# AdaLN block on one core: first group's FFN moved ahead of the last queries and keys, bias preset by ScalarE, last butterfly stage loaded by DMA, last group in halves

## Chip, cores and metric

The kernel runs on one core of a Trainium2 chip. The metric is the device time of one execution in microseconds; the median of three runs is given for the kernel before, and one more execution was profiled.

## What is computed

The reference is one transformer block on an input of 4 x 1024 x 128 (fp32):

```
h = layernorm(x) * (1 + ca) + sa            # sa, ca, ga, sb, cb, gb: silu(c) @ wmod, one row of each per batch
q, k = elu(h Wq' + bq) + 1, elu(h Wk' + bk) + 1      # 16 heads of 8
v = h Wv' + bv
ctx = q (k' v) / (q . (sum k + 1e-6))       # linear attention
attn = layernorm(ctx Wd' + bd + h) * gamma + beta
x = x + ga * attn                           # |ga|, |gb| at least 0.25
h = layernorm(x) * (1 + cb) + sb
h = gelu(butterfly(h W_exp + b_exp) + up_bias)       # 9 stages over 512
y = butterfly(h) W_con + b_con + down_bias
x = x + gb * y
```

## The kernel before

The 4096 rows are cut into eight groups of 512 rows (four tiles of 128); two groups make a batch. Each engine has an order of its helper calls written out by hand; nothing but semaphores ties the engines together, so an instruction that waits holds back all that stands behind it on its engine.

Attention needs sums over a whole batch. For a group g the steps are: layer norm 1 (statistics on VectorE, scales on GpSimd `scale1`, application on ScalarE/VectorE), transposes of the tiles (`transposes1`, TensorE), `qk_product(g, 0)` and `(g, 1)`, then the elu as `clamp` (ScalarE relu), `exps` (ScalarE) and `phi` (VectorE max). `sums(g)` accumulates keys against the normalized rows into bank 6; when both groups of a batch are in, `save_g`, `kv_products`, `save_kv` and `m_product` make one 128x128 matrix of the batch. Then each group goes through `divisor` (GpSimd), `divisors` and `divide` (VectorE), `q_transposes`, `attention`, `attention_out`, `stats2`, `scale2` (GpSimd), `norm2` (ScalarE), `gated` (GpSimd), `residual` (VectorE), `scale3` (GpSimd), `norm3` (ScalarE), `transposes3`, `save_h3T`, and the FFN.

Both butterflies are folded into two dense matrices during the kernel: stage weights are loaded (`weights`), spread over partitions by small matmuls (`spread_low`, and `spread_top` for the last stage of 512 values), multiplied up on VectorE (`product_low`, `product_top`) to `r_up` and `r_dn`, and combined with W_exp and W_con (`mix...`, `w_up_product`, `q0_product`). The FFN of a group is then four products `up(g, c)` of 128x512, four `gelu(g, c)`, and sixteen 128x128 products in `down(g, 0..3)` that accumulate in one PSUM bank (`down_bank`); `final(g)` adds the bank to x and SyncE stores the group, 256 KB. `gate_w_down` scales the down weights by the batch's gate.

What lies around the change: the constant rows of a batch (`rep`: 1+ca, gate times gamma, gate times beta, gate) are on all partitions. The first comes from `silu_copies` on GpSimd, four products `ca_rows` on TensorE and `save_ca` on VectorE. The other three are columns (`columns`, GpSimd), transposed (`rows_transpose`), copied by `save_rows`, written to DRAM and read back to all partitions by SyncE. The last bias (gate times b_con + down_bias) is split in three bf16 parts, goes the same way into `fb_p`, and a matmul of 3 rows by 512 columns puts it in the down bank ahead of the first `down` product of each group (L1321). The three banks 2 to 4 serve q/k products and up products; all eight groups' q/k products are done before the first `up`. SyncE issues its loads in the order of the program and waits only ahead of the rows.

Of the kernel before, what the change touches and what calls it, by code (L numbers as in the profile page):

```python
# [10 lines left out]
BF16 = mybir.dt.bfloat16  # L11

P = 128
# [9 lines left out]
TRANSPOSES = ("n0 w n1 n2 n3 r n4 n5 q0 q1 n6 d n7 b q2 q3 f0 q4 f1 q5 f2 q6 f3 q7 f4 f5 f6 f7").split()  # L23
# [4 lines left out]
PRODUCTS = ("i0 wd i1 i2 i3 k0 m0 a0 a1 k1 q0 m1 wu a2 k2 a3 m2 k3 a4 m3 a5 a6 a7").split()  # L28


RAW = 16 * 8
# [5 lines left out]
def adaln_block_kernel(nc, x_in, Wq, bq, Wk, bk, Wv, bv, Wd, bd, gamma, beta, W_exp, b_exp, up_w, up_bias,  # L37
# [12 lines left out]
    rows_dram = nc.dram_tensor("rows_dram", [3, B, D], F32)  # L50
    fb_dram = nc.dram_tensor("fb_dram", [3, B, D], BF16)

    with ExitStack() as ctx:
# [24 lines left out]
        brow = sb("brow", [1, 3, P])  # L78
# [6 lines left out]
        fbt = sb("fbt", [P, 3, B])  # L85
        fbh = sb("fbh", [P, 3, B], BF16)
        colbuf = sb("colbuf", [P, 44])
# [11 lines left out]
        rep = sb("rep", [P, B, 4, D])  # L99
        fb_p = sb("fb_p", [3, B, D], BF16)  # L100
        ones3 = sb("ones3", [3, P], BF16)

# [61 lines left out]


        picked = act[:, 1, 0:2, :].rearrange("p c (t n) -> p (c t) n", n=P)
        hT = [hT3[:, 0, :], hT3[:, 1, :], hT3[:, 2, :], act[:, 1, 2, :]]
        f1 = wmod_s[:, 0:CH * (D + 1)].rearrange("p (c j) -> p c j", c=CH)
        sc_rep = rep[:, :, 1, :]
        rowbuf = wmod_s[0:12, 5 * D - 96:6 * D - 96]  # L170
        fb_h = wmod_s[0:44, 6 * D - 96:6 * D - 32].bitcast(BF16)

# [9 lines left out]
        raw_in = [sem(f"raw_in{i}") for i in range(2)]  # L182
        wexp_in = sem("wexp_in")
# [3 lines left out]
        fb_out = sem("fb_out")  # L187
        fb_in = sem("fb_in")
# [27 lines left out]
        col_zero = sem("col_zero")  # L216
        col_step = sem("col_step")
        fb_step = sem("fb_step")
        screp_ready = sem("screp_ready")
        rep0_mm = sem("rep0_mm")  # L220
        rep0_ready = sem("rep0_ready")
        rows_ready = sem("rows_ready")
# [4 lines left out]
        sel8_mm = [sem(f"sel8_mm{i}") for i in range(2)]  # L227
# [72 lines left out]
        def down_bank(g):  # L300
            return 7 if g < 2 else 6 + g % 2
# [11 lines left out]
        def chosen(t):  # L313
            n = 2 ** (t + 1)
            return bank[7][:, 0:512] if t == NS - 1 else bank[7][:, n - 8:2 * n - 8]

        def product(eng, i, t, to):
# [6 lines left out]
            if t < NS - 1:  # L324
# [6 lines left out]
                                     chosen(t).rearrange("p (m j o) -> p o m j", j=CH, o=2), ALU.mult)  # L331
# [4 lines left out]
        def _(sp):  # L336
# [6 lines left out]
            def weights(i, w):  # L343
# [28 lines left out]
            sp.wait_ge(rows_ready, 1)  # L372
            sp.wait_ge(tr_out, TR["r"] + 1)
            sp.dma_start(rows_dram.ap().rearrange("j b d -> (j b) d"), rowbuf[:, :]).then_inc(scratch_out, 16)
            sp.dma_start(fb_dram.ap().rearrange("j b d -> (j b) d"), fb_h[32:44, :]).then_inc(fb_out, 16)
            sp.wait_ge(scratch_out, 16)
            for b in range(B):
                sp.dma_start(rep[:, b, 1:4, :], bass.AP(tensor=rows_dram, offset=b * D,
                                                        ap=[[0, P], [B * D, 3], [1, D]])).then_inc(rep_in, 16)
            sp.wait_ge(fb_out, 16)  # L380
            sp.dma_start(fb_p[:, :, :], fb_dram.ap()).then_inc(fb_in, 16)

            for g in range(GROUPS):
# [1211 lines left out]
```

## Time and profile before

| | before |
|---|---|
| median of 3 runs | 139.08 us (139.05 to 139.84) |
| the profiled execution: its time | 140.0 us |
| its span, first to last instruction | 138.0 us |
| TensorE busy | 127.5 us (92%) |
| VectorE busy | 94.6 us (69%) |
| ScalarE busy | 96.4 us (70%) |
| GpSimd busy | 95.0 us (69%) |
| mean granted TensorE clock | 1.000 |

The span runs from the first to the last instruction; the execution's own time is 2.0 us longer. TensorE is called busy while a matmul is under way, and the ends of matmuls are modelled. The chain that ended last is followed back from the last instruction, at each step to what released it or to the instruction before it on its engine.

### The profile page before, as it was taken

The page shows a single profiled execution, that of the slowest core. Times are in us where ns is not written, and L with a number is a line of the kernel's source. Part 1 is how long each engine was busy: PE and PEld are TensorE (multiplying, and loading weights), DVE is VectorE, ACT ScalarE, POOL GpSimd, SP SyncE. Part 2 cuts the span into 40 slices and gives each one's busy share as a digit, 9 for nine tenths or more (in the row PEclk, how much of TensorE's full clock was granted, in tenths as well). Part 3 has the DMA queues.
Part 4 walks back from the last instruction along what each step waited for, and adds up shares of the span by engine and source line. Part 5 has one row for each costly group of instructions (what it writes and reads, how often), then busy time and mean ns, then how long its engine had stood idle before and what let it go on. Part 6 is the DMA issues. An engine that isn't in the chain of part 4 may idle for free.

```text
span 138.0 us, 2492 instructions
## 1 busy us (share of the span) xinstructions
PE 127.5 (92%) x744; PEld 97.4 (71%) x744; DVE 94.6 (69%) x343; ACT 96.4 (70%) x194; POOL 95.0 (69%) x143
## 2 busy tenths in 40 slices
PE   0696899999999998998999999999999999999990
PEld 0472698788788697977488496695794848759390
DVE  4869794895999999868999989693967506200102
ACT  4123769888949958998798856978786896453610
POOL 7586588635878999398999999997995792700000
PEclk9999999999999999999999999999999999999999
DMA  4798013000610000000000200200013002020202
GB/s 129 217 300 237 15 12 86 5 0 3 196 36 0 5 0 2 0 0 0 5 0 0 76 0 0 83 0 0 2 43 113 0 0 76 0 81 0 76 0 76
DMA packets 7324, 6.46 MB, mean 47 GB/s; under 512 B 2654, under 2 KB 4876, under 8 KB 7312
## 3 DMA queue, kind: packets, MB, share of 16 engines
q1 hardware_dynamic: 7160, 6.18, 14.3%
q8 instruction: 6, 0.10, 0.3%
q10 hardware_dynamic: 152, 0.13, 0.3%
q14 instruction: 6, 0.05, 0.1%
HBM read 4.21 MB, written 2.11 MB: 46 GB/s over the span
## 4 chain that ended last, share of the span: by engine, by line
PE 79%; ACT 6%; DMA 4%; SPq 4%; issue 2%; DVE 1%; ACTq 0%
PE bank L1325 22%; PE bank L1307 20%; PE bank L1187 9%; DMA q<-in_L_attn_Wd_dram 4%; PE bank L1252 4%; PE bank L1287 4%; PE bank L1199 3%; SPq L339 2%; PE bank L1279 2%; PE bank L1295 2%; PE bank L1231 2%; PE bank L1176 2%; PE bank L1321 2%; ACT e L638 2%; PE bank L1366 1%
## 5 line engine op out<-in xcount | busy, mean ns | idle before, releaser
L1325 PE MATMUL bank<-w_down_g,act 128*128 128x128 f32 x256 | 32.0, 278 | 0.0
L1325 PEld LDWEIGHTS bank<-w_down_g,act 128*128 128x128 f32 x256 | 29.9, 192 | 2.3 <-issue 1.6
L1307 PE MATMUL bank<-h3T,w_up 128*128 128x512 f32 x64 | 29.3, 593 | 0.0
L694 ACT ACTIVATE act<-bank,b_up 128x512 f32<-128x512 f32 x32 | 21.3, 681 | 7.7 <-PE bank L1307 7.7
L968 DVE TENSOR_TENSOR x<-bank,x 128x512 f32<-128x512 f32 x8 | 5.5, 686 | 21.3 <-PE bank L1325 21.3
L1307 PEld LDWEIGHTS bank<-h3T,w_up 128*128 128x128 f32 x64 | 11.3, 191 | 10.0 <-issue 10.0
L675 ACT ACTIVATE n<-x,nb,rs 128x128 f32<-128x128 f32 x32 | 13.1, 484 | 2.4 <-POOL nb L466 2.4
L415 POOL TENSOR_TENSOR n<-n,rep 128x512 f32<-128x512 f32 x8 | 10.2, 1276 | 5.3 <-PE bank L1199 5.3
L663 ACT ACTIVATE nh<-hs,nb,rs 128x128 f32<-128x128 f32 x32 | 13.1, 487 | 0.5 <-POOL nb L458 0.5
L625 ACT ACTIVATE n<-x,nb,rs 128x128 f32<-128x128 f32 x28 | 11.6, 486 | 2.4 <-POOL nb L444 2.4
L463 POOL TENSOR_TENSOR rs<-ve,power 128x4 f32<-128x4 f32 x8 | 8.8, 1097 | 6.4 <-DVE ve L964 6.2
L1187 PE MATMUL bank<-wp,hT 128*128 128x256 f32 x48 | 12.8, 393 | 0.0
L897 DVE TENSOR_TENSOR qk<-e,bank 128x512 f32<-128x512 f32 x16 | 10.2, 680 | 2.6 <-ACT e L644 2.6
L638 ACT ACTIVATE e<-bank,one 128x512 f32<-128x512 f32 x16 | 10.7, 690 | 1.7 <-PE bank L1187 1.7
L433 POOL TENSOR_TENSOR nh<-nh,rep 128x512 f32<-128x512 f32 x8 | 10.2, 1274 | 2.5 <-ACT nh L663 2.5
L421 POOL TENSOR_TENSOR x<-x,rep 128x512 f32<-128x512 f32 x8 | 10.1, 1274 | 1.0 <-DMA rep<-rows_dram 1.0
L427 POOL TENSOR_TENSOR qz<-qk,ks_rep 128x512 f32<-128x512 f32 x8 | 10.1, 1278 | 0.4 <-DVE ks_rep L908 0.4
L684 ACT ACTIVATE h3T<-bank,sbc,cb 128x512 f32<-128x512 f32 x8 | 6.2, 777 | 5.7 <-PE bank L1295 5.7
L1187 PEld LDWEIGHTS bank<-wp,hT 128*128 128x128 f32 x48 | 8.7, 198 | 1.5 <-issue 0.4
L455 POOL TENSOR_TENSOR rs<-ve,power 128x4 f32<-128x4 f32 x8 | 8.8, 1096 | 1.3 <-DVE ve L947 1.1
L440 POOL TENSOR_TENSOR rs<-ve,power 128x8 f32<-128x8 f32 (+1 forms) x5 | 7.0, 1402 | 2.9 <-DVE ve L883 2.9
L1199 PEld LDWEIGHTS bank<-qk,n 128*128 128x128 f32 x64 | 8.2, 192 | 0.8 <-DVE qk L897 0.3
(153 smaller groups left out, 257.5 us busy)
## 6 DMA issues: line engine op xcount, KB each, us to landing
x<-L_attn_input_tensor_dram SPq DMA_DIRECT2D x8, 256.0 KB, 5.2
out_dram<-x SPq DMA_DIRECT2D x8, 256.0 KB, 2.0
rep<-rows_dram SPq DMA_DIRECT2D x4, 192.0 KB, 3.3
wmod_s<-in_L_wmod_dram SPq DMA_DIRECT2D x1, 256.0 KB, 3.5
q<-in_L_ffn_W_exp_dram SPq DMA_DIRECT2D x1, 256.0 KB, 2.9
wcon_s<-in_L_ffn_W_con_dram SPq DMA_DIRECT2D x1, 256.0 KB, 2.6
wmod_s<-in_L_wmod_dram ACTq DMA_DIRECT2D x1, 128.0 KB, 2.7
q<-in_L_attn_Wq_dram SPq DMA_DIRECT2D x1, 64.0 KB, 2.5
```

The lines of the kernel that those rows point to most:

```text
L415: pool.tensor_tensor(tiles(n1, g), tiles(n1, g), per_tile(g // 2, 0), ALU.mult).then_inc(r_done, 1)
L433: pool.tensor_tensor(nh[:, g % 2, :, :], nh[:, g % 2, :, :], per_tile(g // 2, 1), ALU.mult).then_inc(gg_done, 1)
L625: ins = sc_e.activation(n1[:, s, :], x[:, s, :], ACT.Identity, bias=nb1[:, s:s + 1], scale=rs1[:, s:s + 1])
L638: sc_e.activation(e[:, i % 4, :], bank[2 + i % 3][:, :], ACT.Relu, bias=one[:, :], scale=-1.0).then_inc(below_done, 1)
L663: ins = sc_e.activation(nh[:, g % 2, t, :], hs[:, g % 2, t, :], ACT.Identity, bias=nb2[:, g % 2, t:t + 1], scale=rs2[:, g % 2, t:t + 1])
L675: ins = sc_e.activation(n3[:, g % 2, t, :], x[:, 4 * g + t, :], ACT.Identity, bias=nb3[:, g % 2, t:t + 1], scale=rs3[:, g % 2, t:t + 1])
L694: sc_e.activation(act[:, g % 2, c, :], bank[2 + u % 3][:, :], ACT.Gelu, bias=b_up[:, c:c + 1]).then_inc(gelu_done, 1)
L897: dve.tensor_tensor(qk[:, s:s + 2, :].rearrange("p t d -> p (t d)"), e[:, i % 4, :], bank[2 + i % 3][:, :], ALU.max).then_inc(phi_done, 1)
L1187: ins = pe.matmul(bank[2 + i % 3][:, t * 2 * D:(t + 1) * 2 * D], hT[g % 4][:, at:at + P], wp[:, b, 0:2 * D], start=True, stop=True)
L1199: ins = pe.matmul(bank[6][:, b * D:(b + 1) * D], n1[:, s, :], qk[:, s, D:2 * D], start=(k == 0 and t == 0), stop=(k == 1 and t == TILES - 1))
L1307: pe.matmul(bank[2 + u % 3][:, :], w_up[:, c, :], h3T[:, g % 2, :], start=True, stop=True).then_inc(up_mm, 1)
L1325: ins = pe.matmul(to[:, t * P:(t + 1) * P], act[:, g % 2, c, t * P:(t + 1) * P], w_down_g[:, g // 2, c, :], start=False, stop=(c == CH - 1 ...
```

## The change

The constant rows become five, all by one path: `ca_rows`, `save_ca` and `silu_copies` go, `columns` writes 1+ca, the two gated affine rows, the gate and the gated bias as fp32 columns without the bf16 split, and each batch's five rows are read back with one DMA of 320 KB. SyncE waits for the rows directly behind the stage weights, ahead of the last loads.

The last bias is no longer a matmul. `preset(g)` on ScalarE copies the row over the four tiles into the down bank, and the down products accumulate on it.

The last butterfly stage is read from DRAM to all partitions (`top_weights`, four DMAs of 256 KB, behind the rows); `spread_top` goes, and `product_top` reads it from SBUF.

The last group's down products go to two banks, 7 and 5, two tiles each; the halves are added and stored apart.

The orders of all four engines are rewritten. The q/k products of groups 6 and 7 come behind the first FFN's `up` products, with a load of the Exp table and a second one of the Gelu table on ScalarE. A list `CHAIN` says which of banks 2 to 4 each q/k or up product takes. `down_bank` is 7 but for groups 4 and 6.

```diff
-RAW = 16 * 8
+RAW = 16 * 7
 def down_bank(g):
-    return 7 if g < 2 else 6 + g % 2
+    return 6 if g in (4, 6) else 7
 # SyncE
-    for t in range(2, NS):
+    for t in range(2, NS - 1):
...
 weights(0, up_w)
 weights(1, down_w)
+sp.wait_ge(tr_out, TR["r"] + 1)
+sp.dma_start(rows_dram.ap().rearrange("b j d -> (b j) d"), rowbuf[:, :]).then_inc(scratch_out, 16)
+sp.wait_ge(scratch_out, 16)
+for b in range(B):
+    sp.dma_start(rep[:, b, :, :], bass.AP(tensor=rows_dram, offset=5 * b * D,
+                                          ap=[[0, P], [D, 5], [1, D]])).then_inc(rep_in, 16)
+top_weights(1, down_w)
+top_weights(0, up_w)
 sp.dma_start(wcon_s[:, :, :], W_con.rearrange("(p c) d -> p c d", c=CH)).then_inc(wcon_in, 16)
...
+def top_weights(i, w):
+    n = 2 * HID
+    for h in range(2):
+        sp.dma_start(raw[64 * h:64 * h + 64, i, n:2 * n],
+                     bass.AP(tensor=w.tensor, offset=w.offset + (NS - 1) * n + h - 1,
+                             ap=[[0, 64], [1, n]])).then_inc(top_in[i], 16)
 # GpSimd order, first part
 bias_one()
-silu_copies()
-input_scale(1)
 scale1(0); scale1(1); scale1(2)
-scale1(3); input_scale(2); input_scale(3); columns()
-attention_diagonal(); scale1(4)
-scale_r(0); scale_r(1); divisor(0); divisor(1); scale_r(2)
-add_beta(0); add_beta(1); add_beta(2); scale2(0)
-scale_r(3); divisor(2); divisor(3); gated(0)
-mix1(0, q1); scale2(1); mix1(1, q2); mixed1(); scale3(0)
+columns(); input_scale(1); input_scale(2); input_scale(3)
+scale1(3); scale1(4); attention_diagonal()
+add_beta(0); divisor(0); divisor(1); add_beta(1)
+scale_r(0); add_beta(2); scale_r(1); scale_r(2); divisor(2)
+scale2(0); divisor(3); scale_r(3); gated(0)
+scale2(1); mix1(0, q1); mix1(1, q2); gated(1); scale3(0)
...
 # ScalarE
+def preset(g):
+    sc_e.wait_ge(rep_in, 16 * B)
+    if g == 0:
+        sc_e.wait_ge(prod_step[1], NS - 3)
+    else:
+        before = [f for f in range(g) if down_bank(f) == down_bank(g)]
+        if before:
+            sc_e.wait_ge(out_done, before[-1] + 1)
+        else:
+            sc_e.wait_ge(gT_ready, B)
...
+    sc_e.copy(bank[down_bank(g)][:, :].rearrange("p (t d) -> p t d", t=TILES),
+              per_tile(g // 2, 4)).then_inc(preset_done, 1)
 # VectorE
 def product_top(i, to):
-    dve.wait_ge(sel8_mm[i], 1)
+    dve.wait_ge(top_in[i], 32)
 # TensorE
 def down(g, c):
     if c == 0:
         pe.wait_ge(wdg_done, g // 2 + 1)
-        (waits for the bank, by group)
-        pe.matmul(to[:, :], ones3[:, :], fb_p[:, g // 2:g // 2 + 1, :].to_broadcast([3, TILES, D]),
-                  start=True, stop=False, skip_group_check=True)
+        pe.wait_ge(preset_done, g + 1)
 # TensorE order around the first FFN, after the change
+qk_product(5, 0); qk_product(5, 1); q_transposes(3); attention(2); sums(4)
+transposes3(0); attention(3); sums(5)
+up(0, 0); up(0, 1); kv_products(2); up(0, 2); up(0, 3)
+m_product(2); qk_product(6, 0); qk_product(6, 1)
+down(0, 0); down(0, 1); down(0, 2); down(0, 3)
+q_transposes(4); transposes3(1); qk_product(7, 0); qk_product(7, 1)
+q_transposes(5); attention(4); sums(6); up(1, 0); attention(5)
+up(1, 1); up(1, 2); up(1, 3); sums(7); down(1, 0)
...
```

At the start of TensorE's order `qk_product(0, 0)`, `(0, 1)` and `(1, 0)` now stand directly behind `wd_transpose`; before, `input_weights(1)`, `first_transposes` and `ca_rows` stood there. ScalarE's order has `preset(1)` behind `gelu(1, 0)`, `preset(2)` behind `gelu(2, 1)`, `preset(3)` and `preset(4)` behind `gelu(3, 2)`, `preset(5)` ahead of `gelu(4, 0)`, `preset(6)` ahead of and `preset(7)` behind `gelu(6, 0)`. VectorE's order around the first FFN has `residual(0)` ahead of `phi(4)`, `residual(1)` ahead of `phi(5)`, and `phi(6)`, `final(0)` and `phi(7)` behind `divide(5)`. The layer norm of groups 4 to 7, the transposes and the combination of weights move with the rest.

## Rows read from the trace of the kernel before

**Rows 1.** Windows: stretch, its length, busy time of each engine, granted clock, DMA share, GB/s.

```profile
20.00:54.10 34.10, 33.93 (x219) 28.36 (x217) 28.87 (x80) 28.61 (x57) 25.60 (x36) 1.00 0.13 34
54.10:65.35 11.25, 10.30 (x69) 8.80 (x70) 8.94 (x29) 10.69 (x19) 8.60 (x9) 1.00 0.00 0
65.35:134.83 69.48, 69.44 (x413) 50.20 (x411) 40.57 (x141) 48.53 (x98) 46.95 (x61) 1.00 0.07 28
134.83:138.00 3.17, 0.00 (x0) 0.00 (x0) 0.69 (x1) 0.00 (x0) 0.00 (x0) 1.00 0.22 83
```

**Rows 2.** Chain that ended last, in order of time: start, us, what.

```profile
16.85 1.71 PE bank L1366 x8
...
37.13 1.09 PE bank L1252 x2
...
42.92 0.89 PE bank L1199 x8
...
45.32 0.87 PE bank L1187 x4
...
72.86 0.44 PE bank L1295 x4
...
78.95 0.32 PE bank L1321
79.27 2.88 PE bank L1325 x24
...
82.58 0.89 PE bank L1325 x8
```

**Rows 3.** Timeline of VectorE: gate, first `phi`, end of `stats2(0)`; start, us, line, instruction.

```profile
17.19 0.17 DVE L1031 SCALAR_TENSOR_TENSOR gate<-gsign,gabs 128x8 f32<-128x8 f32 x1
...
23.02 1.28 DVE L897 TENSOR_TENSOR qk<-e,bank 128x512 f32<-128x512 f32 x2 [1.85 <-ACT e L644]
...
43.49 0.17 DVE L947 TENSOR_SCALAR ve<-mv 128x4 f32<-128x4 f32 x1
```

**Rows 4.** Timeline of SyncE: second stage weights, rows out, rows back.

```profile
16.90 4.56 SPq L349 DMA_DIRECT2D raw<-_L_ffn_down_weights_dram  x7
...
32.67 0.32 SPq L374 DMA_DIRECT2D rows_dram<-wmod_s  x1
...
33.97 1.97 SPq L378 DMA_DIRECT2D rep<-rows_dram  x4
```

**Rows 5.** Timeline of GpSimd between the rows' landing and `scale3(0)`.

```profile
39.51 3.75 POOL L421 TENSOR_TENSOR x<-x,rep 128x512 f32<-128x512 f32 x3 [1.01 <-DMA rep<-rows_dram]
43.73 1.02 POOL L455 TENSOR_TENSOR rs<-ve,power 128x4 f32<-128x4 f32 x1 [0.48 <-DVE ve L947]
...
45.37 1.28 POOL L415 TENSOR_TENSOR n<-n,rep 128x512 f32<-128x512 f32 x1
...
50.30 1.06 POOL L522 TENSOR_TENSOR q<-q,raw 128x512 f32<-128x512 f32 x1
...
57.80 1.04 POOL L463 TENSOR_TENSOR rs<-ve,power 128x4 f32<-128x4 f32 x1 [2.26 <-DVE ve L964]
...
59.29 2.05 POOL L531 TENSOR_TENSOR q<-q,raw 128x512 f32<-128x512 f32 x2
```

**Rows 6.** Timeline of ScalarE around the first `norm3` and the load of the Gelu table.

```profile
59.51 1.64 ACT L675 ACTIVATE n<-x,nb,rs 128x128 f32<-128x128 f32 x4
...
61.76 1.06 ACT L644 ACTIVATE e<-e 128x1024 f32<-128x1024 f32 x1
62.84 1.28 ACT L742 ACT_TABLE_LOAD   x1
64.14 0.78 ACT L684 ACTIVATE h3T<-bank,sbc,cb 128x512 f32<-128x512 f32 x1
```

**Rows 7.** Groups by line: a PSUM copy on ScalarE; and, forms apart, 256 columns on VectorE.

```profile
L632 ACT COPY hT<-bank 128x512 f32<-128x512 f32 x6 | 3.5, 580 | 1.0 <-PE bank L1176 1.0
...
L325 DVE TENSOR_TENSOR n<-n,bank 128x256 f32<-128x256 f32 x2 | 0.8, 422 | 0.1
```

More of the change, by code:

```diff
@@ L595, in _ @@
             add_beta(4)
+            divisor(6)
+            divisor(7)
+            add_beta(5)
+            scale2(5)
             gated(4)
-            scale2(5)
-            add_beta(5)
             gated(5)
             scale3(4)
-            scale_r(6)
+            gate_w_down(2)
             scale3(5)
@@ L777, in _ @@
             save_qT(0)
+            norm1(5, 0)
+            clamp(4, 0)
+            save_g(1)
+            preset(0)
+            norm1(6, 0)
             save_qT(1)
-            clamp(4, 0)
             clamp(4, 1)
             norm1(7, 0)
-            save_g(1)
+            save_rT()
+            save_n1T(5)
+            norm2(0)
+            save_n1T(6)
+            save_q0()
+            save_n1T(7)
+            save_m(1)
             exps(4)
-            save_n1T(6)
-            save_rT()
+            norm2(1)
@@ L804, in _ @@
-            clamp(7, 1)
-            exps(7)
-            gelu_table()
-            save_h3T(0)
-            save_g(3)
+            save_qT(3)
+            save_h3T(0)
+            gelu_table(0)
+            save_g(2)
+            norm3(1)
             gelu(0, 0)
             gelu(0, 1)
-            save_m(2)
-            norm2(2)
             gelu(0, 2)
             gelu(0, 3)
-            norm3(1)
+            exp_table()
+            clamp(6, 0)
+            clamp(6, 1)
+            save_m(2)
@@ L816, in _ @@
+            exps(6)
+            norm2(2)
+            norm2(3)
             save_qT(4)
+            clamp(7, 0)
+            clamp(7, 1)
             save_h3T(1)
-            norm2(3)
+            save_qT(5)
+            exps(7)
+            gelu_table(1)
             gelu(1, 0)
+            preset(1)
             gelu(1, 1)
             gelu(1, 2)
+            gelu(1, 3)
             norm3(2)
-            gelu(1, 3)
-            save_qT(5)
+            save_g(3)
             save_h3T(2)
-            save_m(3)
+            norm3(3)
@@ L841, in _ @@
[L841 removed]
             norm3(5)
             save_h3T(4)
+            save_h3T(5)
+            preset(5)
             gelu(4, 0)
+            gelu(4, 1)
             norm2(6)
[L846 removed]
             gelu(4, 2)
[L848 removed]
+            norm2(7)
             gelu(4, 3)
[L850 removed]
             gelu(5, 0)
@@ L1143, in _ @@
             divide(6)
-            residual(3)
-            final(1)
             divide(7)
-            attention_out(5)
-            stats2(5)
+            final(2)
             residual(4)
@@ L1177, in transposes1, with chain @@
                 ins.then_inc(tr_mm, 1)
+            def chain(name):
+                i = AT[name]
+                if i >= 3:
+                    last = CHAIN[i - 3]
+                    g, part = int(last[1]), int(last[3])
+                    if last[0] == "Q":
+                        pe.wait_ge(phi_done, 2 * g + part + 1)
+                    else:
+                        pe.wait_ge(gelu_done, CH * g + part + 1)
+                return bank[2 + i % 3]
             def qk_product(g, h):
@@ L1360, in modulation2 @@
                 ins.then_inc(mod4_mm, 1)
-            def ca_rows():
-                pe.wait_ge(screp_ready, 1)
-                pe.wait_ge(brep_ready, 1)
-                for b in range(B):
-                    ins = pe.matmul(bank[6][:, b * D:(b + 1) * D], sc_rep[:, b, :], wmod_s[:, D:2 * D], start=True,
-                                    stop=True)
-                ins.then_inc(rep0_mm, 1)
             def first_transposes():
@@ L1493, in _ @@
             down(0, 2)
+            down(0, 3)
             q_transposes(4)
             transposes3(1)
-            down(0, 3)
+            qk_product(7, 0)
+            qk_product(7, 1)
+            q_transposes(5)
             attention(4)
+            sums(6)
             up(1, 0)
+            attention(5)
             up(1, 1)
@@ L1507, in _ @@
             down(1, 3)
-            m_product(3)
+            kv_products(3)
             up(2, 0)
@@ L1511, in _ @@
             up(2, 2)
-            q_transposes(6)
-            attention(5)
             up(2, 3)
+            transposes3(3)
             down(2, 0)
```

496 lines of the change are left out of this document (232 added, 264 removed).

## The prediction

> **What bounds the kernel now.** I read the shares of the engines first, then the windows, then the chain of waits, then each engine's timeline. The shares say TensorE; the windows say where. From 65.35 us, the first `up` product, to 134.83 TensorE is busy for 69.44 of 69.48 us [rows 1]: whatever leaves this stretch comes off the end, if the other engines keep up, and they have room (VectorE 40.57, ScalarE 48.53, GpSimd 46.95 us busy). From 20 to 54.1 it is busy for 33.93 of 34.10 us, but here the others are near full too (VectorE 28.87, ScalarE 28.61), and from 54.1 to 65.35 ScalarE with 10.69 of 11.25 us is fuller than TensorE with 10.30 [rows 1]. So before the first FFN TensorE is only one of several limits, and work taken off it there counts only until the next one shows. Behind TensorE's last product lie 3.17 us: one addition on VectorE, 0.69 us, and the last store.
>
> **Part 1, work that leaves TensorE.** In the chain a bias matmul takes 0.32 us, and the 24 `down` matmuls behind it 2.88 us where three times a later `down` would be 3 x 0.89 = 2.67 [rows 2]: 0.53 us a group, 8 x 0.53 = 4.2 us, all in the saturated stretch. The two `spread_top` give 2 x 1.09 = 2.2 us and `ca_rows` 1.71 us [rows 2] (at full rate, 8 x 0.11 = 0.9, as `sums` has it): 3.1 to 3.9 us in the early part.
>
> **Part 2, how early the first `up` can start.** Its inputs go through `norm3(0)`. I follow the new orders by hand, with the durations of the rows.
>
> *Start.* The gate is ready at 17.19 + 0.17 = 17.4 us on VectorE [rows 3]; in the new order one `stats1` block still stands ahead of it, so I keep 17.0 to 17.4. `columns` (five short operations, about 1.2 us) now waits for it on GpSimd with `input_scale(1)` queued behind, so TensorE, in order at `rows_transpose` and `input_weights(1)`, waits till about 18.5. That wait costs little, since the three q/k products ahead of it now run from about 14.7, and `exps(0)` ends at 19.8: the first `phi` starts at 19.9 instead of 23.02 [rows 3].
>
> *Rows.* SyncE's eight DMAs of the second stage weights end at 16.90 + 4.56 = 21.5; one fewer in each set at 4.56/7 = 0.65 makes 20.2, later than the rows' copy at 18.8, so the queue sets it. Before, the rows went out at 32.67, the reads were issued from 33.97 and GpSimd got them at 39.51 [rows 4, 5]: 5.5 us for 4 x 192 KB. Now 4 x 320 KB are issued from 21.5. Bounds: the same 5.5 us, or all of it in proportion, 5.5 x 5/3 = 9.2. Latency doesn't scale, so I take 6.9: rows at 28.4 us, eleven earlier than before.
>
> *GpSimd.* A 512-column product takes a start-to-start 3.75/3 = 1.25 us, a `scale2` 45.37 - 43.73 = 1.64 and a `scale3` 59.29 - 57.80 = 1.49 (I take 1.5 for each), a `mix` 1.06 [rows 5]. From the rows to the end of `scale3(0)` the new order has 13 products, 3 scales and 2 mixes: 16.2 + 4.5 + 2.1 = 22.8 us, so 51.2 at the earliest. But `scale2(0)` needs `stats2(0)`, and VectorE's order from `phi(0)` to its end adds up to 20.4 us (before, with other work between, it was 43.66 - 23.02 = 20.6 [rows 3]); with about 0.9 us of waiting for `exps` this is 41.2. From there GpSimd has 1.5 + 1.25 + 1.25, a wait of 0.8 for `norm2(0)`, 1.25 + 1.5 + 2.1 + 1.25 + 1.5: 53.7 us. `norm3(0)` takes 1.64 [rows 6]: 55.4, where the kernel before had 61.15. TensorE then has `transposes3(0)`, `attention(3)` and `sums(5)`, 0.44 + 0.97 + 0.89, with a short wait for the copy of group 3's queries: the first `up` at 58.0 us instead of 65.35. TensorE itself has only about 33 us of work between 18.7 and there, so it idles for some 6 us: the 3 to 4 us taken off it in part 1 are not gained a second time.
>
> The loads of the last stage (four DMAs of 256 KB behind the rows, some 4 us by the same rate) land near 32.5; `product_top` comes on VectorE near 41, and `q0_product` on TensorE near 45. Hidden; were that cover gone, `r_dn` and with it `w_up` would wait.
>
> **Part 3, what is left from the first `up`.** 69.48 us before, less the eight biases, 4.2, plus what now stands behind it: `qk_product` of groups 6 and 7, 4 x 0.87; `sums(6)` and `(7)`, 2 x 0.89; `kv_products(2)` and `m_product(2)`, 0.9 [rows 2]: 69.5 - 4.2 + 6.1 = 71.4 us. Does it stay full? ScalarE gains two table loads at 1.28 us each [rows 6] and eight presets. A copy of 512 columns out of PSUM takes 0.58 us [rows 7]; into PSUM from SBUF no row shows it, so I bound it by nothing below and by the 0.78 us of the 128x512 activation with column operands [rows 6] above, and take the 0.58 of the nearest row: 4.6 us, 0 to 6.2. Rows 1 leave ScalarE 69.48 - 48.53 = 21 us of room, of which these 7.2 and the moved `clamp` and `exps` of two groups (some 4.5) take half. In order, `gelu(0, 0)` waits behind the table and `norm3(1)` until 60.0; `up(0, 3)` needs its bank at 61.0, so it doesn't stall. `gate_w_down(0)`, four GpSimd operations behind `scale3(1)`, ends at 61.5, and `down(0, 0)` comes at 64.0. The presets wait for `final` of the group before in bank 7, with a gelu queued behind them; the tightest is group 2: `down(1, 3)` ends at 82.0, `final(1)` at 82.7, `preset(2)` at 85.9 behind `gelu(2, 1)`, and TensorE comes to `down(2, 0)` at 86.3. Only `up(5, 1)` waits, about 0.5 us, for a gelu queued behind `norm2(6)`. TensorE ends at 58.0 + 71.4 + 0.5 = 129.9 instead of 134.83.
>
> On the table loads a page speaks against the change. Here the last `exps` ends at 62.82, the load starts at 62.84, and the next activation starts at 64.14, 0.02 us behind its end [rows 6]: 1.28 us a load and nothing beside. The Trainium skill (ScalarE: Activation LUTs, What ACT_TABLE_LOAD costs) counts a drain of about 1.38 us to every switch as well, some 2.66 us in all. By that two more loads would be 5.3 us and not 2.6; the rows don't bear it out.
>
> **Part 4, the tail.** The last addition covers 256 columns, 0.42 us by the row of that width [rows 7], against 0.69. A store of half the size saves nothing to 0.2 us. Tail 3.17 - 0.27 - 0.05 = 2.85.
>
> **Sum.** Span 129.9 + 2.85 = 132.8; with the 2.0 us around it 134.8 against the profiled execution's 140.0. The median of the runs lies 0.9 us below that execution, so 133.9 us.
>
> **Rivals.**
> - *TensorE stays as full before the first FFN as it is now.* For it: it does so today with the same engines [rows 1], and my replay adds up whole durations where neighbours overlap by some hundredths. Then the first `up` comes at 18.7 + 33 = about 52 to 54 us, and the end 4 to 6 us sooner: 128 to 130 us. Against it: the two chains in part 2. 0.20.
> - *The gain is eaten behind the first `up`.* Seven of eight groups' presets hang on `final` of an earlier group, through VectorE and ScalarE in order, and seven groups share one bank. If VectorE's `final(g)` comes 2 us late for three or four groups (it stands behind `residual` and `stats2`, which hang on GpSimd), each is a TensorE stall of 1 to 1.5 us behind its preset: 3 to 6 us, 137 to 140 us. For it: GpSimd is the fullest of the helpers early in that stretch. Against: 21 us of room. 0.17.
> - *A table load costs a drain* in this order, between the groups' gelu and `clamp`: twice 1.4 us in ScalarE where `gelu(1, 0)` at 75 sets `up(1, 3)` at once: 2.8 us, 136.7 us. 0.03.
> - *The rows come late, slower than before.* GpSimd's first operation behind `attention_diagonal` is now `add_beta(0)`, which waits for the rows, and `divisor(0)`, on which `divide(0)` and all attention hangs, is queued behind it; before, the divisors stood ahead. From rows to first `up` is at least 22.8 + 1.64 + 2.3 = 26.7 us. The end is the same as before when the first `up` is at 134.83 - 71.9 = 62.9, so when rows land at 36.2; above 37.6 it is slower by 1%. Rows at 39.5, as now, give 66.2 + 71.9 + 2.85 + 2.0 - 0.9 = 142.1 us. It takes 11 us more than I have for the queue, through `columns` or the DMA with 1.3 MB. 0.10.
> - My forecast: 0.50.
>
> **How the numbers follow.** About 1% (1.4 us) is what a measurement can tell from no change. Faster by over 1% (below 137.7) are the forecast, the first and third rivals and a third of the second: 0.79. Within 1%: two thirds of the second, 0.11. Slower: 0.10. The range leaves out the late rows, the upper half of the second rival, and the fullest cases of the first: 129.8 to 137.8.
>
> **What would show it.** First `phi` near 19.9 us; GpSimd's first `add_beta` released by the rows' DMA at 28 to 29; idle pieces on TensorE between 19 and 58 of about 6 us together, released by `tr_out` copies and `divide`; `norm3(0)` near 53.8; the first `up` near 58; TensorE full from there to about 130; presets of about 0.6 us; no gap behind a table load. I am wrong if the first `up` is outside 55 to 61, or TensorE idles over 2 us behind it.

## The result and the profile after

The changed kernel took 138.26 us (median of 20 executions, 136.13 to 140.02) and the kernel before 139.74 (20 executions, 138.19 to 140.57). The ratio is 0.985, with an interval of 0.981 to 0.989: faster by 1.5% (by the medians 1.1%, or 1.5 us), where I had forecast 133.9 us and, at the most, 137.8. A ratio, here and below, leaves out the executions more than 1.5% above the fastest of their kernel, here 11 of the changed kernel's 20, and the medians don't.

The profiled execution took 137.16 us, with a span of 135.4. Shares of the engines in it, by the page:

```profile
span 135.4 us, 2454 instructions
PE 118.9 (88%) x724; PEld 94.3 (70%) x724; DVE 95.1 (70%) x342; ACT 102.6 (76%) x204; POOL 94.3 (70%) x133
```

Its windows (length; then busy time and instructions of TensorE, its weight loads, VectorE, ScalarE, GpSimd; granted clock, DMA share, GB/s):

```profile
20.00:54.00 34.00, 28.37 (x188) 24.29 (x187) 30.29 (x87) 27.87 (x59) 26.95 (x33) 1.00 0.30 80
54.00:60.00 6.00, 4.24 (x35) 3.70 (x34) 5.60 (x15) 5.32 (x11) 5.84 (x7) 1.00 0.00 0
60.86:132.62 71.76, 71.76 (x446) 55.40 (x444) 43.05 (x147) 59.02 (x116) 48.97 (x61) 1.00 0.07 27
```

From the first `up` on, TensorE is never idle, as in [rows 1]. Between 20 and 54 us it had 34.00 - 28.37 = 5.6 us of idle pieces where [rows 1] had 0.17. From 54 us to the first `up` another 1.8 us went, 6.00 - 4.24. What TensorE waited for, over the whole execution (total, times, longest, us; the last of them lies ahead of 20 us):

```profile
PE bank L1327 <- DVE qn L958: 3.2, 4, 1.0
PE bank L1242 <- ACT w_down_g L633: 1.0, 1, 1.0
PE bank L1301 <- ACT q L756: 1.0, 1, 1.0
PE bank L1343 <- ACT b_raw L752: 0.8, 1, 0.8
PE bank L1418 <- POOL colbuf L513: 0.7, 1, 0.7
```

The first of them is `divide`, on which `q_transposes` hangs, and `divide` hangs on GpSimd, which was waiting itself. GpSimd's timeline (start, length, line, operation, the idle time before it and what ended that):

```profile
30.70 1.28 POOL L431 TENSOR_TENSOR x<-x,rep 128x512 f32<-128x512 f32 x1 [4.92 <-DMA rep<-rows_dram]
```

`add_beta(0)` waited 4.92 us for the rows and started at 30.70, not 28.4. The chain that ended last goes from the rows through the `divisor(0)` queued behind it (`qz`) to VectorE's `divisors(0)` (`den`):

```profile
24.07 6.47 DMA rep<-rows_dram
31.93 1.29 POOL qz L437
33.25 0.70 DVE den L949
```

VectorE's timeline has the wait that this makes:

```profile
33.25 0.69 DVE L949 TENSOR_REDUCE den<-qz 128x64 f32<-128x512 f32 x1 [1.91 <-POOL qz L437]
```

SyncE's queue shows what went out behind the rows:

```profile
22.18 2.32 SPq L383 DMA_DIRECT2D rep<-rows_dram  x4
24.54 1.19 SPq L359 DMA_DIRECT2D raw<-_L_ffn_down_weights_dram  x2
25.77 1.23 SPq L359 DMA_DIRECT2D raw<-in_L_ffn_up_weights_dram  x2
```

The four reads of the rows were issued from 22.18 to 24.50, and 0.04 us later came the four loads of the last stage, 1 MB, and from 27.04 on W_con, 256 KB.

### The profile page after: what moved, and what is told of

Its sections match the earlier page's. It is cut to its first block, busy times and chain, and to the rows that moved or that the text cites. A ratio compares the mean times of both kernels' runs of the same rounds, so it can differ in the third digit from the quotient of the medians.

```text
span 135.4 us, 2454 instructions
## 1 busy us (share of the span) xinstructions
PE 118.9 (88%) x724; PEld 94.3 (70%) x724; DVE 95.1 (70%) x342; ACT 102.6 (76%) x204; POOL 94.3 (70%) x133
## 4 chain that ended last, share of the span: by engine, by line
PE 56%; POOL 13%; DMA 10%; DVE 9%; issue 5%; SPq 4%; ACT 1%; POOLq 0%; DVEq 0%; ACTq 0%
PE bank L1364 21%; PE bank L1352 20%; DMA rep<-rows_dram 5%; DMA x<-L_attn_input_tensor_dram 4%; PE bank L1335 3%; PE bank L1343 3%; PE bank L1242 3%; POOL rs L465 2%; PE bank L1253 2%; DVE qn L958 2%; POOL qz L437 2%; POOL nh L443 2%; POOL q L524 2%; SPq L383 1%; PE bank L1327 1%
## 5 line engine op out<-in xcount | busy, mean ns | idle before, releaser
L1364 PE MATMUL bank<-w_down_g,act 128*128 128x128 f32 x256 | 30.7, 275 | 0.0
L1352 PE MATMUL bank<-h3T,w_up 128*128 128x512 f32 x64 | 29.8, 593 | 0.0
L1016 DVE TENSOR_TENSOR x<-bank,x 128x512 f32<-128x512 f32 x7 | 4.8, 692 | 15.5 <-PE bank L1364 15.4
L1242 PE MATMUL bank<-wp,hT 128*128 128x256 f32 x48 | 11.8, 387 | 0.0
L465 POOL TENSOR_TENSOR rs<-ve,power 128x4 f32<-128x4 f32 x8 | 9.6, 1202 | 1.0 <-DVE ve L981 0.9
L473 POOL TENSOR_TENSOR rs<-ve,power 128x4 f32<-128x4 f32 x8 | 9.1, 1141 | 1.2 <-DVE ve L998 1.1
L1335 PEld LDWEIGHTS bank<-m_mat,qT 128*128 128x128 f32 x64 | 7.8, 191 | 1.4 <-issue 1.2
```

Source lines behind the costliest of these rows:

```text
L465: pool.tensor_tensor(rs2[:, k, :], ve2[:, k, :], power[:, 0:TILES], ALU.pow).then_inc(rs2_done, 1)
L1242: ins = pe.matmul(to[:, t * 2 * D:(t + 1) * 2 * D], hT[g % 4][:, at:at + P], wp[:, b, 0:2 * D], start=True, stop=True)
L1335: ins = pe.matmul(bank[5][:, t * P:(t + 1) * P], qT[:, g % 2, t * P:(t + 1) * P], m_mat[:, g // 2, :], start=(t == 0), stop=True, skip_gro ...
L1352: pe.matmul(chain(f"U{g}.{c}")[:, :], w_up[:, c, :], h3T[:, g % 2, :], start=True, stop=True).then_inc(up_mm, 1)
L1364: ins = pe.matmul(to[:, t * P:(t + 1) * P], act[:, g % 2, c, t * P:(t + 1) * P], w_down_g[:, g // 2, c, :], start=False, stop=(c == CH - 1 ...
```

## The experiments

Each kernel was run five rounds beside the kernel before. "The clock" is the granted clock of TensorE, as a mean over an execution: 1.000 is the full 2.4 GHz, and a window with 0.50 is one at 1.2 GHz.

**The changed kernel once more.**

> The changed kernel again, to have its granted clock and spans beside the kernel before on one chip. Theory A (clock): the idle pieces that TensorE now has before the first up let the granted clock fall in part of the executions, so most runs show a mean clock below 1.000 (0.975 to 0.99) and those are 1 to 3 us longer, while the kernel before shows 1.000 in nearly all. Rival (the rows are all of it): the clock has nothing to do with the order; both kernels show the same mix of clocks. In both the ratio to before is 0.98 to 0.99.

137.94 us (136.76 to 139.50), ratio 0.9885 [0.984, 0.993]. The clock, 1.000 in the first profiled execution, was below 0.99 in five of these six, and in 17 of the 20 of the result; the three at 1.000 took 136.13, 136.13 and 137.16 us, the 17 took 136.94 to 140.02. The profiled one took 138.67 us, its clock 0.988. Its windows:

```profile
34.00:36.00 2.00, 1.23 (x8) 0.68 (x6) 1.75 (x3) 0.27 (x1) 2.00 (x3) 1.00 0.21 44
36.00:38.00 2.00, 0.80 (x4) 0.81 (x5) 2.00 (x3) 0.00 (x0) 2.00 (x2) 0.65 0.00 0
38.00:40.00 2.00, 2.00 (x11) 2.00 (x10) 1.86 (x7) 1.65 (x5) 2.00 (x3) 0.50 0.00 0
40.00:42.00 2.00, 1.86 (x17) 1.67 (x15) 1.42 (x4) 1.15 (x4) 1.98 (x2) 1.00 0.00 0
```

And TensorE's timeline there:

```profile
37.20 1.11 PE L1327 MATMUL bank<-ident,qn 128*128 128x128 f32 x4 [1.97 <-DVE qn L958]
38.10 1.92 PE L1253 MATMUL bank<-qk,n 128*128 128x128 f32 x8
40.80 1.06 PE L1253 MATMUL bank<-qk,n 128*128 128x128 f32 x8
```

The rows landed later still, `add_beta(0)` at 31.64. TensorE then was idle for 1.97 us ahead of `q_transposes(0)`, the clock fell to half, and eight products of `sums` took 1.92 us, against 1.06 for eight of them at full rate a little later. The first `up` started at 62.3. The executions that weren't profiled show only their mean clock, not where it fell. So there were two candidates: the rows that land late, and the clock that falls behind idle pieces.

**The rows alone on the queue.** The last stage's loads wait till the rows have landed.

> Edit: SyncE waits for the rows' landing before it issues the loads of the last stage, so the rows have the DMA engines to themselves. Theory B (the 1 MB behind them shares the engines with the rows): rows at 28.2 to 28.8 us instead of 30.7, first up near 58.5 instead of 60.9, time 2 to 2.5 us below the changed kernel (ratio to before 0.965 to 0.972). Rival (the rows' own 1.3 MB set it): rows stay at 30 or later, last stage lands 3 to 4 us later but still ahead of VectorE's use at 43.3, time as the changed kernel.

```
             top_weights(1, down_w)   # ahead of it:
+            sp.wait_ge(rep_in, 16 * B)
```

136.04 us (135.35 to 136.46), ratio 0.9755 [0.972, 0.979]: 2 us less than the changed kernel. GpSimd:

```profile
28.57 1.28 POOL L432 TENSOR_TENSOR x<-x,rep 128x512 f32<-128x512 f32 x1 [2.75 <-DMA rep<-rows_dram]
```

28.57, where I had forecast 28.4. The reads were issued at 22.17, as before; what had gone was the megabyte behind them, and W_con, which the same wait holds back. From 28 to 30 us the DMA engines (their share is the last but one figure) were full in the changed kernel and nearly idle here:

```profile
28.00:30.00 2.00, 0.98 (x10) 0.74 (x8) 1.70 (x8) 1.97 (x4) 0.00 (x0) 1.00 1.02 234
28.00:30.00 2.00, 0.99 (x10) 0.75 (x7) 1.67 (x8) 1.97 (x4) 1.43 (x2) 1.00 0.04 10
```

The first `up` came at 59.9, and that with the clock at 0.50 from 50 to 52 us. Five of the six had the clock at 0.998 or more, where the changed kernel had four of 26; so the 2 us are the rows and the clock together.

**The same, and the divisors ahead of the rows' addition.**

> Edit: as the one before, and divisor(0) and (1) ahead of add_beta(0) on GpSimd, so that they no longer wait for the rows. Theory (the queue behind the rows' wait is what delays the first divide): first divisor at 28.3 us, divide(0) no longer late, stats2(0) ends near 40 instead of 43.4, first up 57 to 58, time 3 us below the changed kernel. Rival (the two chains, VectorE's and GpSimd's, are full anyway): no better than the rows alone, first up near 58.5.

```
-            add_beta(0)
             divisor(0)
             divisor(1)
+            add_beta(0)
```

136.08 us (135.07 to 137.26), ratio 0.9737 [0.970, 0.977]. By clock the six fall apart: 135.07 and 135.28 at 0.997 and 0.999, 136.00 to 137.26 for the four at 0.987. The first `up` came at 59.0 in the profiled one, at 0.999. The median is that of the rows alone: moving the divisors bought nothing clear, where I had expected another microsecond. GpSimd waits now for the sums of the keys, no longer for the rows, and starts at 28.64 where it started at 28.57:

```profile
28.64 2.50 POOL L438 TENSOR_TENSOR qz<-qk,ks_rep 128x512 f32<-128x512 f32 x2 [2.64 <-DVE ks_rep L943]
```

**The idle pieces filled.** On top of that, 20 products of the identity with itself, read by nobody, at seven places of TensorE's order where it had waited; they lie in the gaps and feed nothing.

> Edit on the kernel with the rows alone and the divisors first: products of the identity with itself, 0.22 us each, whose results are never read, stand in TensorE's order ahead of six waits between 29 and 57 us (4, 2, 2, 5, 4 and 3 of them), to fill the idle pieces. Nothing of the real work is less. Theory (idle pieces let the clock fall, and that costs time): granted clock 1.000 in the profile from 30 to 60 us, runs closer together, median 0.5 to 1 us lower than without them (136.1), so 135 to 135.5. Rival (the clock doesn't matter, since TensorE waits there anyway): time the same or up to 1 us longer by products that end late.

```
+            def fill(name, n):
+                to = chain(name)
+                for _ in range(n):
+                    pe.matmul(to[:, 0:P], ident[:, :], ident[:, :], start=True, stop=True)
...
+            fill('Q3.0', 4)
...
```

135.17 us, and all six within 135.11 to 135.25; ratio 0.9681 [0.963, 0.973]. The clock was 1.000 in four and 0.997 in two. It computes the whole result and beats both kernels, the one before by 4.5 us. A window of it:

```profile
50.00:60.00 10.00, 9.79 (x72) 8.69 (x71) 9.40 (x26) 9.28 (x20) 9.68 (x13) 1.00 0.00 0
```

TensorE is busy for 9.79 of 10 us here; the same window of the kernel without the filler had 8.23, and of the changed kernel 8.04. The first `up` stays where it was, at 58.9, and the time is that of the two unfilled executions in which the clock had held (135.07 and 135.28): the filler shortens nothing, it only removes the executions in which the clock fell, 0.9 us of the median, and with them the spread of 2 us.

**The same filler in the changed kernel**, its rows left late.

> Edit on the changed kernel itself, rows and order of GpSimd as they are: only the same unread products stand in TensorE's gaps between 29 and 60 us. Theory (a large share of what the changed kernel lost against the forecast is clock, not waiting): granted clock 0.997 or more in most executions, median 136.5 to 137 instead of 138.1, and the spread of 3 us falls to under 1.5. Rival (the clock follows the late rows, whose gap of 1 to 2 us at q_transposes(0) isn't filled): clock 0.975 to 0.988 in half the runs, time as before.

138.09 us (137.12 to 139.72), ratio 0.987 [0.980, 0.993], the clock still at 0.975 to 0.988 in three of six. With later rows the gaps lie elsewhere, and this filler leaves 0.46, 0.63 and 0.68 us open at `q_transposes(0)`, `kv_products` and `q_transposes(1)`. The first `up` came at 61.2.

**More filler in the changed kernel**, 33 products at eleven places, these among them.

> Edit on the changed kernel: as the first filled version, and unread products also at the gap that the late rows make at q_transposes(0) (5), at kv_products(1) (2), q_transposes(1) (3), and one or two more at three others. The rows stay late. Theory (the clock follows the gaps, and the changed kernel's time is rows 2.3 us late plus the clock): granted clock 0.996 or more in all runs, time 137.0 to 137.5 with a spread under 0.7 us; what is left to the filled kernel with timely rows (135.17) is then the rows' own 1.9 to 2.3 us. Rival (late rows and the clock are not separable, or filling costs as much as it saves): 138 or more, clock still 0.975 to 0.988 in half the runs.

137.59 us, ratio 0.9815 [0.975, 0.988]. Now the clock held in all six, at 0.997 to 1.000, and they still took from 136.45 to 139.66. So the clock isn't the whole of the changed kernel's loss, nor of its spread. Nor did the filler pay here: the four unfilled executions of the changed kernel with the clock at 0.998 or more took 136.13 to 137.16 us, the three such of the kernel with less filler 137.12 to 137.57. Whether the filler costs something beside late rows, or these four had rows that landed early, no run separates. GpSimd in the profiled one (137.61 us):

```profile
31.16 1.27 POOL L431 TENSOR_TENSOR x<-x,rep 128x512 f32<-128x512 f32 x1 [5.39 <-DMA rep<-rows_dram]
```

In the five profiled executions that issue the loads right behind the rows (the fifth is that of the bias matmul, below), `add_beta(0)` started at 30.11, 30.70, 30.79, 31.16 and 31.64. I take this to vary further in the executions that weren't profiled, and to be the spread; against it, the earliest of the five has its first `up` at 61.2, no sooner than the others (60.9, 61.8, 61.3 and 62.3), and none of the long ones (139.4 and above) of the changed kernel or of the filled ones was profiled, so it stays an inference.

**Only the biases by ScalarE.** The kernel before, with its orders and its two `spread_top`; the bias as a further row of `rep`, copied into the bank behind `gelu(g, 0)`, no bias matmul.

> The kernel before with one part of the change alone: the last bias as a fifth constant row and ScalarE's preset instead of the bias matmul, all other orders as before. Forecast's part 1: 8 x 0.53 = 4.2 us leave TensorE's full stretch, ScalarE has room, so the time falls by 3.5 to 4.5 us and may come out below the changed kernel. Rival (presets stall the down products in ScalarE's order, or the first down waits for another engine): 0 to 1.5 us.

```
-            sp.dma_start(fb_dram.ap().rearrange("j b d -> (j b) d"), fb_h[32:44, :]).then_inc(fb_out, 16)
...
-                sp.dma_start(rep[:, b, 1:4, :], bass.AP(tensor=rows_dram, offset=b * D,
-                                                        ap=[[0, P], [B * D, 3], [1, D]])).then_inc(rep_in, 16)
+                sp.dma_start(rep[:, b, 1:5, :], bass.AP(tensor=rows_dram, offset=b * D,
+                                                        ap=[[0, P], [B * D, 4], [1, D]])).then_inc(rep_in, 16)
```

137.21 us (136.21 to 137.82), ratio 0.984 [0.981, 0.988]: as much as the whole change. From the first `up` to TensorE's end it took 67.1 us (64.08 to 131.15), not the 69.5 less 4.2 = 65.3 of my term. Part of the rest is a wait for ScalarE's copy:

```profile
119.20 1.13 PE L1308 MATMUL bank<-w_down_g,act 128*128 128x128 f32 x8 [0.70 <-ACT bank L678]
```

**A bias matmul back in the changed kernel.** Three rows of zeros in bf16, added to each group's bank on top of the presets.

> Edit on the changed kernel: the bias matmul of 3 rows by 512 columns stands again ahead of each group's down products, with zeros, on top of the preset. It measures what the removed matmul is worth where TensorE is full. Forecast's step: 8 x 0.53 = 4.2 us longer than the changed kernel. Rival: it hides in the pipeline between weight load and matmul, and is worth 8 x 0.32 = 2.6 us or less.

```
+                    pe.wait_ge(z3_ready, 1)
+                    pe.matmul(to[:, :], z3[:, 0, :], z3[:, :, :].to_broadcast([3, TILES, D]), start=False, stop=False,
+                              skip_group_check=True)
```

142.09 us (139.44 to 143.48), against 138.26 and 137.94: 3.8 to 4.2 us for eight. The clock was below 0.99 in nine of the twelve, nearly as often as in the changed kernel; the three at 0.999 or more took 139.44 to 140.06, against 136.13 to 137.16 for the four of the changed kernel at 0.998 or more, 3.5 us by their medians. In its profile the stretch from the first `up` is 75.75 us (61.75 to 137.50) against 71.76, so 4.0, or 0.50 a group. The end of its chain of waits shows the small matmul again ahead of its group's `down` products:

```profile
133.40 0.32 PE bank L1365
133.72 3.78 PE bank L1371 x32
```

**The presets and the last stage's loads, in the old orders.** The kernel with the presets only, and the loads in place of `spread_top`.

> Edit on the kernel before with the preset alone: the last butterfly stage is also loaded by DMA, directly behind the stage weights (at 21 us, when SyncE has nothing else to do), and spread_top goes; orders as before. If TensorE bounds the part ahead of the first up as it does there (33.93 of 34.10 us busy), the first up comes 1 to 2.2 us earlier and the time falls by as much against the preset alone (0.984 of before), to 0.970 to 0.977. If VectorE and ScalarE bound it, it stays at 0.984.

```
-            spread_top(1)
...
-            spread_top(0)
...
+            top_weights(1, down_w)
+            top_weights(0, up_w)
```

139.90 us (137.53 to 140.74), so by the medians 2.7 slower than without the loads (137.21); the ratio, 0.992 [0.987, 0.998], is that of the five with the clock at 1.000. Two matmuls fewer made it slower. VectorE's last-stage products, here:

```profile
40.03 1.77 DVE L321 TENSOR_TENSOR r_dn<-n,raw 128x512 f32<-128x512 f32 x1
47.36 2.02 DVE L321 TENSOR_TENSOR r_up<-n,raw 128x512 f32<-128x512 f32 x1
```

and with the presets only, where they read PSUM:

```profile
39.81 1.07 DVE L318 TENSOR_TENSOR r_dn<-n,bank 128x512 f32<-128x512 f32 x1
45.92 1.08 DVE L318 TENSOR_TENSOR r_up<-n,bank 128x512 f32<-128x512 f32 x1 [0.18 <-PE bank L1243]
```

VectorE loses 1.6 us, TensorE gets two gaps of 1.5 us ahead of products that hang on VectorE, and the clock falls in seven of the twelve (139.87 to 140.74); the five at 1.000 took 137.53 to 139.38, with a median of 138.14, so that 0.9 of the 2.7 us are there without the clock. A window behind the second gap:

```profile
56.00:58.00 2.00, 2.00 (x7) 1.75 (x8) 1.97 (x5) 0.89 (x3) 0.91 (x1) 0.50 0.00 0
```

**The last stage by matmul, in the new orders.** The kernel with the rows alone and the divisors first, `spread_top` back and the loads gone; `preset(0)` moves behind `save_up_bias`, as bank 7 is in use till then, and `product_top(0)` behind `attention_out(1)` and `divisors(2)`.

> Edit on the kernel with rows alone and divisors first, nothing filled: the last butterfly stage is spread by matmuls again (2 x 1.09 us on TensorE, in a part where it has 6 us to spare), and its 1 MB of loads goes. Theory (work that leaves TensorE there buys nothing, and its absence makes the gaps that let the clock fall): time 135.2 to 136.2, no longer than with the loads (136.1), clock 1.000 more often. Rival (the loads are worth what the matmuls cost): 1 to 2 us longer.

```
+            spread_top(1)
...
+            spread_top(0)
...
-            top_weights(1, down_w)
-            top_weights(0, up_w)
```

137.77 us (137.24 to 138.27), ratio 0.987 [0.983, 0.992]: 1.7 slower than with the loads (136.08), first `up` at 61.1 against 59.0. The clock fell in four of the six, as often as with the loads; the two at 0.997 or more took 137.24 and 137.39, against 135.07 and 135.28. I had expected no loss. In the new orders the loads pay, if the rows go first. `r_up` waits here for `spread_top(0)`, which waits for `r_dn`:

```profile
44.81 1.07 DVE L327 TENSOR_TENSOR r_up<-n,bank 128x512 f32<-128x512 f32 x1 [0.74 <-PE bank L1319]
```

One thing is quicker here. The power of `scale2(0)` on GpSimd runs beside VectorE's `product_top`. With that out of PSUM, in this kernel, and out of SBUF, in the one with the loads (where both products lie beside it), it took

```profile
42.10 1.02 POOL L453 TENSOR_TENSOR rs<-ve,power 128x4 f32<-128x4 f32 x1 [0.33 <-DVE ve L969]
41.63 1.82 POOL L466 TENSOR_TENSOR rs<-ve,power 128x4 f32<-128x4 f32 x1 [0.32 <-DVE ve L982]
```

**The fastest kernel without the halves.**

> Edit on the kernel with rows alone, divisors first and gaps filled (135.17): the last group in one bank, one addition of 512 columns and one store, as in the kernel before. Forecast's part 4 gives the halves 0.3 us (0.42 for 0.69 us on VectorE), so 135.4 to 135.5. Rival (the first half's addition starts only 0.4 us ahead of the end of the products, so both queue and nothing or a loss remains): 135.1 to 135.2.

```
-            final_half()
-            final_rest()
+            final(7)
```

135.52 us (135.47 to 135.64) against 135.17: the halves are worth 0.35 us.

Its trace shows something else. The last stage's loads, which wait for the rows, were issued at 29.48, so the rows came 1.1 us later than in the kernel with the rows alone (28.42), yet the first `up` is at 58.8, and the executions lie within 0.17 us. GpSimd did the divisors meanwhile:

```profile
28.50 2.51 POOL L434 TENSOR_TENSOR qz<-qk,ks_rep 128x512 f32<-128x512 f32 x2 [2.71 <-DVE ks_rep L933]
30.96 2.53 POOL L428 TENSOR_TENSOR x<-x,rep 128x512 f32<-128x512 f32 x2
```

So with the divisors first, rows at 29.5 cost nothing; that order may be a part of the small spread. The divisors first in the changed kernel, with its loads right behind the rows, would separate the two edits, and wasn't run.

**The kernel before once more.**

> The kernel before, unchanged, as a run of its own, for its clock. If idle pieces on TensorE are what lets the clock fall, its mean granted clock is 1.000 in all or nearly all executions, since before its first up TensorE idles for well under 1 us at a time. If the clock falls by itself now and then, it shows the same 0.975 to 0.99 as the changed kernel. Ratio to itself 1.00.

139.17 us (138.11 to 139.77), ratio 0.996 [0.992, 1.000], the clock 0.998 or more in all twelve. So the kernel before has a spread of its own with the clock held. Its profiled execution here took 138.53 us where the first took 140.0, and its first `up` started at 63.9, not 65.35. The rows had gone out 1.4 us sooner (31.25 for 32.67 [rows 4]) and `add_beta(0)` started at 37.76 for 39.51 [rows 5]; so here the difference arises ahead of the rows' transfer. Where, I haven't followed up.

## Why the prediction was wrong, step by step

The direction was right, the size wasn't: 1.5 us gained, not 5. Forecast and profiled execution differ by 137.16 - 134.8 = 2.4 us: 2.9 us of it lie ahead of the first `up` (60.86 for 58.0), and the rest came out 0.5 shorter. By the forecast's own signs the profiled execution would still pass (60.86 is within 55 to 61, and TensorE doesn't idle behind it); the second one, at 62.3, doesn't.

*Start: right.* The first `phi` started at 19.54 (forecast 19.9).

*Rows: the step that failed, in two places.* I scaled the landing time by the bytes of the rows alone, and had the loads of the last stage written down as "behind the rows", as if the queue finished the one ahead of the other. Issued at once behind, they put the rows at 30.1 to 31.6 us; held back, at 28.57, and in three further traces by 28.8 to 29.5. That the first is close to the 28.4 of my term is partly luck: the reads went out at 22.17, not 21.5, and took 6.4 us, not 6.9.

And I had the price of late rows wrong. In my sum GpSimd, from the rows on, was done at 51.2 and VectorE set 53.7, so that rows 2.3 us late would have cost nothing. But `divisor(0)` stands behind `add_beta(0)`, and `divisors(0)` on VectorE behind `divisor(0)`. My sum for VectorE had only 0.9 us of waiting for `exps` in it, and the path stood in a rival alone. In the trace VectorE waited 1.91 us there and `stats2(0)` ended at 43.4; with timely rows and the divisors first it ended at 41.55, where I had 41.2. With the rows' wait alone it is 41.4. `norm3(0)` started at 56.74, and with both edits at 54.85, and these two profiled executions, with the clock at 0.999 or more, took 137.16 and 135.28: 1.9 us each. The medians, 138.26 or 137.94 down to 136.04, hold the clock as well.

The Trainium skill (DMA: Bandwidth & Descriptors, Queues, rings and completion order) says that on each DMA engine descriptors are taken in ring order, but data descriptors carry no barrier, so a later one may finish its write before an earlier one. The delay above fits that and doesn't show it: the traces have the full DMA engines and the late landing, not which descriptor went first.

*GpSimd: 1 us too short.* With timely rows the first `up` came at 59.0, not 58.0, as `norm3(0)` started at 54.85 instead of 53.8. VectorE was right to 0.4 us, `stats2(0)` as above. From there on `scale2(0)`, `scale2(1)` and `scale3(0)` took 2.3, 1.95 and 1.9 us from start to start of the next operation, 6.2 together, where I had 3 x 1.5 = 4.5; against that the wait of 0.8 us for `norm2(0)` didn't come. The powers in them took 1.82, 1.50 and 1.48 us, where [rows 5] has 1.02 and 1.04. The first goes with the loads, by the pair above: beside a `product_top` out of PSUM it is 1.02 us. I had counted nothing for that. Whether the 0.8 us would come off the chain isn't shown, as GpSimd then waited 1.51 us for `norm2(0)` in the kernel without the loads. For the other two no run shows a cause.

VectorE's products vary too. One product of `divide` took 1.66 us where others of the same shape take 0.69:

```profile
34.56 1.66 DVE L958 TENSOR_TENSOR qn<-qk,z 128x512 f32<-128x512 f32 x1
49.45 0.69 DVE L958 TENSOR_TENSOR qn<-qk,z 128x512 f32<-128x512 f32 x1
```

That isn't new, as the kernel before has one of 1.56 us at 52.84, and what it added is within the 0.4 us.

*TensorE's idle pieces: near in size, and their price was missed.* I had "some 6 us" and took them for free. They were 5.6 us from 20 to 54 and 7.4 from 20 to the first `up`, and in 22 of 26 executions of the changed kernel the mean clock was below 0.99; in the traces it fell behind such pieces. In the kernel before it was 0.997 or more in every execution of which I have it. No rival had it. Filling the pieces is worth 0.9 us with timely rows; with late ones the filler raised the clock and the time hardly moved. The Trainium skill (TensorE: Matmul & The Clock Gate, A second HAM failure mode: psum-queue depth-cycling) describes the like in a bf16 kernel that cycles through PSUM banks: TensorE idles briefly between groups of matmuls, often enough that the clock swings between its two levels. The windows here, in fp32, agree: 0.65 and 0.50 behind the 1.97 us, and 1.00 again at 40 us.

*Last stage's loads "hidden": half right.* `product_top` didn't wait for them. But the loads delayed the rows and slowed GpSimd's power, as above, and in the old orders cost VectorE 1.6 us.

*Part 3: right.* From the first `up` to TensorE's end 71.76 us (forecast 71.9), full throughout. ScalarE's copies into PSUM, where I had taken 0.58 us between 0 and 0.78:

```profile
L717 ACT COPY bank<-rep 128x512 f32<-128x512 f32 x7 | 4.0, 587 | 0.1
```

(line, engine, operation, shape, count, then busy us, mean ns of one, idle before). The biases' term is borne out in this order, 4.0 us against 4.2. In the old order the same edit gave 2.4 of 4.2: TensorE's busy time in the stretch fell by 3.1 us, from 69.44 [rows 1] to 66.35, and it stood idle for 0.7, behind a copy. What the other 1.1 us is I haven't found. The half us for `up(5, 1)` didn't come, so the work alone was 0.4 us over my 71.4.

*Table loads: right.* ScalarE:

```profile
60.04 1.28 ACT L763 ACT_TABLE_LOAD   x1
61.33 0.27 ACT L651 COPY gT<-bank 128x128 f32<-128x128 f32 x1
65.64 1.28 ACT L766 ACT_TABLE_LOAD   x1
66.94 1.26 ACT L641 ACTIVATE e<-bank,one 128x512 f32<-128x512 f32 x2
```

1.28 us each, and the next operation 0.01 to 0.02 us behind the end: no drain shows here, so that rival fell.

*Tail: right.* Its chain:

```profile
129.05 3.14 PE bank L1364 x28
132.22 0.42 DVE x L1003
132.66 0.42 DVE x L1010
```

From TensorE's end at 132.62 to the end of the span 2.78 us (forecast 2.85).

*The offset of the median: wrong by 2 us.* I took the median to lie 0.9 us below the profiled execution, as before. The kernel before had been profiled in one of its slower executions (140.0, median 139.74 over 20), the changed one in one of its faster (137.16, median 138.26), with the clock held. With an offset of +1.1 instead of -0.9 I would have said 135.9. But the 2.0 us aren't a cause of their own. With the rows alone, the divisors first and the filler the offset was -0.1 (135.17 against 135.23): 0.8 us of the 2.0 are a calibration on three executions, and the other 1.2 go with the late rows and the clock, which in the profiled execution had held and in 17 of the other 19 hadn't.

In sum: 133.9, plus 2.4 for the profiled execution, plus 2.0 for the offset, is 138.3. By the experiments: 138.26 - 135.17 = 3.1 us go with three edits, the rows' wait, the divisors' place and the filler, and 135.17 - 133.9 = 1.3 us are left, of which 0.8 are the offset; the rest is GpSimd's 1 us less 0.5 us behind it. How the 3.1 divide between late rows and clock isn't settled: the profiled pair gives the rows 1.9, the filled pair, 137.59 and 135.17 with the clock held in all, 2.4, and the unfilled executions with the clock held 0.8 (medians 136.45 of four and 135.70 of seven).

*The rivals.* TensorE didn't stay full ahead of the FFN, and behind it nothing stalled. "The rows come late" had the right place and the right path, but asked for rows 11 us late where they were 1.7 to 3.2; nothing between was on my list. What stays open is what the changed kernel's executions at 139 us and above look like with the clock held.

## What to carry to other kernels

When a transfer sits on the critical path, look at what the same queue issues next: a megabyte with time to spare put it off from 28.4 to 29.5 us to 30.0 to 31.5 here, and one wait ahead of it gave that back. Then look at what is queued behind the instruction that waits for it: the delay went on through `divisor(0)`, which needs no rows. An edit that lets TensorE idle in small pieces isn't free even where another engine sets the time, as the clock may fall; with timely rows cheap unread matmuls in the gaps kept it up and brought all six executions within 0.14 us. And take the offset between profiled execution and median from many executions, for each kernel anew.

## What the runs showed of the hardware

- The granted clock fell to 0.50 behind an idle piece of 1.97 us and a thinly busy stretch ahead of it (1.23 of 2.00 us), and was back at 1.00 by 40 to 42 us, with TensorE busy in between.
- Four reads of 320 KB had landed 6.3 to 7.1 us behind the first issue when nothing followed them (four traces), and 7.7 to 9.6 us behind it with 1.25 MB issued right behind (five traces).
- A 128x512 product on VectorE with both operands in SBUF took 0.69 us, or up to 1.66 beside GpSimd; `product_top` out of SBUF 1.11 to 2.02 us, and 1.04 to 1.08 with one operand in PSUM.
- GpSimd's power of 128x4 took 1.82 to 1.85 us beside a `product_top` out of SBUF, and 1.02 beside one with an operand in PSUM.
- A ScalarE copy of 128x512 from SBUF into PSUM takes 0.587 us, as the one out of PSUM [rows 7].
- With the clock at 0.997 or more, executions of one kernel spread over 1.7 us (kernel before), 3.2 us (the changed kernel with the more filler) or 0.14 us (the fastest). The last differs from the second in the rows' wait, the divisors' place and the filler.
